# One graph-attention layer: word copies two gathers behind, last rounds without look-ahead, late-stage loads moved to SyncE

## The edit

In the half stage the word copy of a step is that of item i+3 in place of i+4, while the gather of the step is still that of item i+5. In both attention stages the last round is written out after the loop, and leaves out all work for items that do not exist; the loop runs over the rounds between, so at least three rounds are run in place of two. The loads in `early` are issued by SyncE at the end of its first stage, `w1T` last, and are awaited at the end of the full stage. In the feed-forward stage ScalarE computes the first weights of the parts (`shares(0)`) behind two of the weight splits in place of four.

```diff
@@ project_and_list, SyncE
+            sp.wait_ge(kv_done, NG * 2 * TG)
+            for dst, src in early:
+                sp.dma_start(dst, src).then_inc(early_in, 16)
             for b in range(2):
                 sp.wait_ge(q_out[b], stored(b))
                 sp.wait_ge(kv_out[b], stored(b))
@@ project_and_list, GpSimd
             pool.wait_ge(late_out, 16 * 3)
-
-            pool.wait_ge(kv_done, NG * 2 * TG)
-            for dst, src in early:
-                pool.dma_start(dst, src).then_inc(early_in, 16)
-            pool.wait_ge(early_in, 16 * len(early))
@@ project_and_list, VectorE
-            link(dve.tensor_scalar(need[:, 0:2], need[:, 0:2], 2.0, None, op0=ALU.max))
+            link(dve.tensor_scalar(need[:, 0:2], need[:, 0:2], 3.0, None, op0=ALU.max))
             link(dve.tensor_copy(rounds[:, 0:2], need[:, 0:2]))
-            link(dve.tensor_scalar(rounds[:, 2:4], need[:, 0:2], -1.0, None, op0=ALU.add))
+            link(dve.tensor_scalar(rounds[:, 2:4], need[:, 0:2], -3.0, None, op0=ALU.add))
@@ attend
-        def each_step(engine, step, count):
+        def each_step(engine, step, last):
 
             for b in range(NB):
                 step(Item(0, b))
-            with engine.Fori(1, count) as k:
+            with engine.Fori(1, last) as k:
                 for b in range(NB):
                     step(Item(k, b))
-
-        REC_AHEAD, KV_AHEAD, WORDS_AHEAD, Q_AHEAD = NB + 2, NB - 1, 4, R3
+            for b in range(NB):
+                step(Item(last, b), NB - 1 - b)
+
+        def follows(n, rest):
+
+            return rest is None or n <= rest
+
+        REC_AHEAD, KV_AHEAD, WORDS_AHEAD, Q_AHEAD = NB + 2, NB - 1, 3 if alone else 4, R3
@@ attend, SyncE
-            def step(it):
-                load_q(it.ahead(Q_AHEAD))
+            def step(it, rest=None):
+                if follows(Q_AHEAD, rest):
+                    load_q(it.ahead(Q_AHEAD))
...
-                if not alone:
+                if not alone and rest is None:
                     load_rec(it.ahead(REC_AHEAD))
...
+            for semaphore, value in landed:
+                sp.wait_ge(semaphore, value)
@@ attend, GpSimd
-            def step(it):
+            def step(it, rest=None):
                 if alone:
-                    take_words(it.ahead(WORDS_AHEAD))
-                    load_kv(it.ahead(KV_AHEAD))
+
+                    if follows(WORDS_AHEAD, rest):
+                        take_words(it.ahead(WORDS_AHEAD))
+                    if follows(KV_AHEAD, rest):
+                        load_kv(it.ahead(KV_AHEAD))
...
-            take_words(Item(0, WORDS_AHEAD - 1))
-            each_step(pool, step, count)
+            if not alone:
+                take_words(Item(0, WORDS_AHEAD - 1))
+            each_step(pool, step, last)
@@ attend, TensorE
-            def step(it):
-                keysT(it.ahead(3), 0)
+            def step(it, rest=None):
+                if follows(3, rest):
+                    keysT(it.ahead(3), 0)
                 for n in range(TU):
                     probT(it, n)
-                if TU > 1:
+                if TU > 1 and follows(3, rest):
                     keysT(it.ahead(3), 1)
-                scores(it.ahead(2))
+                if follows(2, rest):
+                    scores(it.ahead(2))
                 values(it)
@@ feed_forward, ScalarE
-            for i in range(ready(1) - 1):
+            split(0)
+            split(1)
+            shares(0)
+            for i in range(2, ready(1)):
                 split(i)
-            shares(0)
-            split(ready(1) - 1)
@@ layer
+        largest = early.pop()
         early += [(vec[:, n, :], a[name].rearrange("(a o) -> a o", a=1).broadcast_to([P, D]))
-                  for n, name in enumerate(("bo", "g1", "be1", "b2", "g2", "be2"))]
+                  for n, name in enumerate(("bo", "g1", "be1", "b2", "g2", "be2"))] + [largest]
```

More of the change, by code:

```diff
@@ L82, in wait_alone, with project_and_list @@
         engine.sem_inc(passed, 1)
-def project_and_list(nc, a, q_tab, kv_tab, cell_tab, rec_tab, it_tile, it_reset, it_rec, half_tile, half_rec, it_last, rounds, early, zero):
+def project_and_list(nc, a, q_tab, kv_tab, cell_tab, rec_tab, it_tile, it_reset, it_rec, half_tile, half_rec, it_last, rounds, early, early_in, zero):
     with ExitStack() as ctx:
@@ L174, in project_and_list @@
         b_in, c_in = sem("b_in"), sem("c_in")
-        early_in, zero_set = sem("early_in"), sem("zero_set")
+        zero_set = sem("zero_set")
         x_in = [sem(f"x_in_{b}") for b in range(2)]
@@ L704, in _, with attend @@
                 decode(k)
-def attend(nc, CK, kv, spread, q_tab, kv_tab, rec_tab, it_tile, it_rec, it_reset, count_of, most, ctx_out, ident_in, which_in):
+def attend(nc, CK, kv, spread, landed, q_tab, kv_tab, rec_tab, it_tile, it_rec, it_reset, count_of, most, ctx_out, ident_in, which_in):
     KEYS = CK * P
@@ L803, in use @@
                 return self.k * (NB // n) + (self.b // n + 1)
-        def each_step(engine, step, count):
+        def each_step(engine, step, last):
             for b in range(NB):
                 step(Item(0, b))
-            with engine.Fori(1, count) as k:
+            with engine.Fori(1, last) as k:
                 for b in range(NB):
                     step(Item(k, b))
-        REC_AHEAD, KV_AHEAD, WORDS_AHEAD, Q_AHEAD = NB + 2, NB - 1, 4, R3
+            for b in range(NB):
[3 more added lines that the diff above has]
+        REC_AHEAD, KV_AHEAD, WORDS_AHEAD, Q_AHEAD = NB + 2, NB - 1, 3 if alone else 4, R3
         @block.sync
         def _(sp):
-            count = sp.value_load(count_of[0], min_val=2, max_val=most)
+            count = sp.value_load(count_of[0], min_val=3, max_val=most)
+            last = sp.value_load(count_of[1], min_val=0, max_val=most - 3) + 2
             def load_rec(it):
@@ L862, in _ @@
                     load_rec(Item(0, b))
-            each_step(sp, step, count)
-            last = sp.value_load(count_of[1], min_val=1, max_val=most - 1)
+            each_step(sp, step, last)
             store(Item(last, NB - 1))
@@ L869, in _ @@
                 sp.wait_ge(spread_in, 16 * len(spread))
+            for semaphore, value in landed:
+                sp.wait_ge(semaphore, value)
             for b in range(0 if alone else NB):
-                wait_alone(sp, passed, (rec_in[b], count * 16 + 16 * len(range(b, REC_AHEAD, NB))))
+                wait_alone(sp, passed, (rec_in[b], last * 16 + 16 * len(range(b, REC_AHEAD, NB))))
             for b in range(R3):
-                wait_alone(sp, passed, (q_in[b], count * (NB // R3 * 16) + (16 * len(range(b, Q_AHEAD, R3)))))
+                wait_alone(sp, passed, (q_in[b], count * (NB // R3 * 16)))
         @block.gpsimd
         def _(pool):
-            count = pool.value_load(count_of[0], min_val=2, max_val=most)
+            count = pool.value_load(count_of[0], min_val=3, max_val=most)
+            last = pool.value_load(count_of[1], min_val=0, max_val=most - 3) + 2
             def gather(out, src, index, **bounds):
@@ L903, in take_words @@
                 pool.tensor_copy(words[it.b % R3][:, :, :], kv[it.b][:, 0:CK, bass.ds(KVW + tile, WORDS)].bitcast(I32)).then_inc(words_done, 1)
-            def step(it):
+            def step(it, rest=None):
                 if alone:
-                    take_words(it.ahead(WORDS_AHEAD))
-                    load_kv(it.ahead(KV_AHEAD))
-                else:
-                    load_kv(it.ahead(KV_AHEAD))
-                    take_words(it.ahead(WORDS_AHEAD))
-            assert WORDS_AHEAD == KV_AHEAD - 1
+                    if follows(WORDS_AHEAD, rest):
+                        take_words(it.ahead(WORDS_AHEAD))
+                    if follows(KV_AHEAD, rest):
+                        load_kv(it.ahead(KV_AHEAD))
+                else:
+                    if follows(KV_AHEAD, rest):
+                        load_kv(it.ahead(KV_AHEAD))
+                    if follows(WORDS_AHEAD, rest):
+                        take_words(it.ahead(WORDS_AHEAD))
             if alone:
@@ L921, in _ @@
                     take_words(Item(0, b - 2))
-            take_words(Item(0, WORDS_AHEAD - 1))
-            each_step(pool, step, count)
+            if not alone:
+                take_words(Item(0, WORDS_AHEAD - 1))
+            each_step(pool, step, last)
             for b in range(NB):
-                wait_alone(pool, passed, (kv_in[b], count * (16 * CK) + 16 * CK * len(range(b, KV_AHEAD, NB))))
+                wait_alone(pool, passed, (kv_in[b], count * (16 * CK)))
         @block.tensor
@@ L930, in _ @@
             pe.wait_ge(init, 3)
-            count = pe.value_load(count_of[0], min_val=2, max_val=most)
+            last = pe.value_load(count_of[1], min_val=0, max_val=most - 3) + 2
             def keysT(it, u):
@@ L1011, in _ @@
                     scores(Item(0, b))
-            each_step(pe, step, count)
+            each_step(pe, step, last)
         @block.scalar
@@ L1016, in _ @@
```

(41 more changed lines are left out.)

## What the kernel has to compute

```python
def _L0_gnn_ref(h, adj, Wq, bq, Wk, bk, Wv, bv, Wo, bo, W1, b1, W2, b2, ln1_g, ln1_b, ln2_g, ln2_b):
    D_MODEL = 512; N_HEADS = 8; D_K = 64; D_FF = 2048; N = 4096; EPS = 1e-05
    mask = adj.astype(jnp.float32) + jnp.eye(n, dtype=jnp.float32)
    q = (h @ Wq.T + bq).reshape(n, N_HEADS, D_K)
    k = (h @ Wk.T + bk).reshape(n, N_HEADS, D_K)
    v = (h @ Wv.T + bv).reshape(n, N_HEADS, D_K)
    scores = jnp.einsum('nhd,mhd->hnm', q, k) / jnp.sqrt(jnp.float32(D_K))
    scores = jnp.where(mask[None, :, :] == 0, jnp.float32(-1000000000.0), scores)
    attn = jax.nn.softmax(scores, axis=-1)
    ctx = jnp.einsum('hnm,mhd->nhd', attn, v).reshape(n, D_MODEL)
    attn_out = ctx @ Wo.T + bo
    h1 = _layer_norm(h + attn_out, ln1_g, ln1_b)
    ff = jax.nn.relu(h1 @ W1.T + b1) @ W2.T + b2
    h2 = _layer_norm(h1 + ff, ln2_g, ln2_b)
    return h2
```

## Where the time went without the edit

| What | Value |
|---|---|
| median of 3 runs (lowest, highest) | 2108.7 us (2107.89, 2109.37) |
| profiled execution, its own time | 2103.88 us |
| span of its profile | 2102.2 us |
| TensorE busy over the span | 1877.2 us, 89% |
| GpSimd busy over the span | 446.2 us, 21% |
| loads in `early` issued | 327.3 to 331.8 us |
| `w_w1T` (4 MB), issue to landing | 20.0 us |
| `vec` (six of 256 KB), issue to landing, median | 19.7 us |
| first gathers of the half stage, of keys | 355.4 us (list), 361.3 us |
| first gather of the full stage | 622.1 us |
| last matmuls of the full stage end | about 1203.3 us |
| first matmul of the feed-forward stage | 1224.2 us |

### Profiler output for the unedited kernel

The page is one execution under the profiler, slowest core; times in us unless marked ns, Lnnn a source line. Parts: engine busy times, 40 slices in busy tenths (PEclk is TensorE's granted clock), DMA queues, the critical chain, the costliest instruction groups (busy, mean ns, idle before and its releaser), DMA issues. The chain is left out here.

```text
span 2102.2 us, 52139 instructions
## 1 busy us (share of the span) xinstructions
PE 1877.2 (89%) x16530; PEld 1556.9 (74%) x16530; DVE 1310.4 (62%) x3370; ACT 946.1 (45%) x2141; POOL 446.2 (21%) x583
## 2 busy tenths in 40 slices
PE   5999992766637999999999859999999999999997
PEld 4777761554535777777777748888888888888886
DVE  7988873333315777777777776555555555555553
ACT  3222223433325777777877744333333333333332
POOL 0334332222224444444544400000000000000000
PEclk9999996766658999999999969999999999999999
DMA  9999945343339999998899521111111111111100
GB/s 379 390 409 367 355 145 200 102 129 113 97 95 314 300 310 291 318 296 280 273 312 310 171 64 38 38 39 41 41 41 41 41 41 41 41 41 41 41 10 21
DMA packets 170831, 347.42 MB, mean 165 GB/s; under 512 B 41900, under 2 KB 107836, under 8 KB 162064
## 3 DMA queue, kind: packets, MB, share of 16 engines
q0 software_dynamic: 47840, 159.87, 23.2%
q1 hardware_dynamic: 106960, 157.36, 21.7%
q10 hardware_dynamic: 15968, 29.41, 3.9%
HBM read 314.97 MB, written 60.31 MB: 179 GB/s over the span
## 5 line engine op out<-in xcount | busy, mean ns | idle before, releaser
L1350 PE MATMUL ff_hid_ps<-ff_hT,ff_high 128*128 128x256 f32 x2048 | 374.9, 283 | 1.7 <-DVE ff_hT L1543 1.7
L1350 PEld LDWEIGHTS ff_hid_ps<-ff_hT,ff_high 128*128 128x128 f32 x2048 | 322.3, 189 | 9.2 <-DVE ff_hT L1543 2.1
L1366 PE MATMUL ff_w_ps<-ff_high,ff_hid 128*128 128x512 f32 x1024 | 322.9, 396 | 0.0
L1023 ACT ACTIVATE att_kT<-att_tr_ps 128x512 f32<-128x512 f32 x291 | 176.3, 606 | 320.4 <-PE att_tr_ps L941 320.4
L941 PE MATMUL att_tr_ps<-att_ident,kv 128*128 128x128 f32 x1164 | 204.2, 302 | 113.2 <-DMA kv<-kv_tab,att_pick 78.0
L1431 ACT ACTIVATE it_tile<-ff_hid_ps,ff_b 128x256 f32<-128x256 f32 x256 | 107.4, 471 | 438.4 <-PE ff_hid_ps L1350 438.4
L880 POOL DMA_INDIRECT kv<-kv_tab,att_rec x250 | 252.8, 1011 | 190.3 <-issue 119.1
L1350 PE MATMUL ff_hid_ps<-ff_hT,rest_w1T 128*128 128x256 f32 x1024 | 290.2, 283 | 0.0
L1104 DVE TENSOR_REDUCE att_gmax<-att_s_ps 128x4 f32<-128x1024 f32 (+1 forms) x166 | 179.7, 1083 | 134.9 <-ACT att_s L1037 78.9
L1591 DVE TENSOR_TENSOR ff_hid<-it_tile,ff_hid 128x512 fp32r<-128x512 f32 x128 | 88.3, 690 | 256.1 <-ACT ff_hid L1434 253.1
L1037 ACT ACTIVATE att_s<-att_s_ps,att_negm 128x256 f32<-128x256 f32 (+1 forms) x656 | 241.7, 474 | 0.0
(11 more groups left out here) (272 smaller groups left out, 2729.9 us busy)
## 6 DMA issues: line engine op xcount, KB each, us to landing
qkv_adj<-in_adj_tab SPq DMA_DIRECT2D x64, 1024.0 KB, 9.3
att_qT<-q_tab SPq DMA_DIRECT2D x168, 128.0 KB, 2.1
ctx_items<-att_left SPq DMA_DIRECT2D x120, 132.0 KB
kv_tab<-qkv_kv ACTq DMA_DIRECT2D x6, 2056.0 KB, 22.9
qkv_x<-in_xT ACTq DMA_DIRECT2D x8, 1024.0 KB, 12.7
it_reset<-in_x SPq DMA_DIRECT2D x16, 512.0 KB, 3.4
it_rec<-ctx_items SPq DMA_DIRECT2D x62, 132.0 KB, 2.7
ff_half<-ctx_items SPq DMA_DIRECT2D x61, 132.0 KB, 2.7
```

What stands on the lines that cost most here:

```text
L1023: act.activation(kT[it.b % R2][:, u * PAIRS:(u + 1) * PAIRS, :].rearrange("p c k -> p (c k)"), tr_ps[:, :], ACT.Copy)\
L1350: mm = pe.matmul(hid_ps[:, n % 2, j * RF:(j + 1) * RF], part(1, k)[:, i, f * P:(f + 1) * P], hT[l][:, i, :], start=(i, l, k) == todo[0], s ...
L1366: mm = pe.matmul(w2_ps[:, t, :], hid[l][:, n % RING, j * RF + t * P:j * RF + (t + 1) * P], part(2, k)[:, n * FB + j, :], start=start, stop ...
```

## Expected

The half stage was taken as bound by one gather in flight. Terms of 95, 12, 3, 6 and under 1 us made about 116 us, taken as 112 for contention, giving 1997 us, range 1978 to 2024.

## Timing with the edit

The edit saved 5.5% of the run time.

| | before | changed |
|---|---|---|
| median of 4 runs (lowest, highest) | 2109.03 us (2107.89, 2111.44) | 1991.88 us (1991.22, 1995.89) |
| ratio, 95% interval | | 0.9447, [0.9431, 0.9463] |
| profiled execution, its own time | 2103.88 us | 1995.89 us |
| span of its profile | 2102.2 us | 1993.9 us |

The kernel is 117 us faster by the medians, and the two profiled executions differ by 108.3 us. These two go by stage as follows; a stage is taken to begin with VectorE's first instruction in it.

The account below looks back on a forecast made before the run.

Parts of the forecast that it names:

- The pace of an item: Half stage: two overlapping gathers cut an item from 5.73 to about 3.1 us, 95 us over about 36 gathers.
- The premise that the clock would rise with the load: Half stage: a busier TensorE is granted nearly the whole clock, up from 0.73.
- The end of the half stage: Half stage's end: five gathers and the other look-ahead vanish behind the last item, worth 12 us.
- The drain itself: Half stage's end: the pipeline must still drain, 20 us of drain and landing taken off the saving.
- the old end: Half stage's end before the change: 5 intervals of 5.7 us plus the last landing of 4.4 us.
- The moved loads: First stage no longer waits 20 us for 4 MB behind its end; loads compete with first gathers; 6 us counted.
- ScalarE's order: Feed-forward stage: the order of ScalarE's splits gives under 1 us, since VectorE waits little for the shares.
- the end of the full stage: Full attention stage's end: the change gives some 3 us.
- contention: Whole sum: the gain of about 116 us is taken as 112 us to allow for contention.
- The other side: Half stage: 4 MB load delays first gathers 20 us, TensorE stays at slow clock, 2115 us; chance of slower 0.02.

## Afterwards

### Why the prediction was right in its total, and where its steps were not

**The main cause.** The half stage of attention ran with one indirect gather in flight, since GpSimd, in order, waited for a gather to land before it issued the next. Copying the words two gathers behind let two overlap, and a half item fell from 5.73 to 3.11 us. Between the first gather of keys and that of the last real item the traces differ by 92.2 us. With the word copy alone put back the kernel took 2089.7 us against 1991.9 us. With the word copy left three items ahead, as changed, but the gather pulled in to four, so that one was in flight, it took 2091.6 us (one run): it is the overlap, not the timing of the words.

**The pace of an item.** The forecast was a bound of 2.9 us by the halved gather cycle, about 3.1 us with TensorE next in line, and 95 us in all. Measured were 3.11 us and 92.2 us. The premise that the clock would rise with the load held: from 0.73 to 1.00 granted, and TensorE's own work for a half item fell from 3.5 to 2.5 us. Without that, TensorE's 3.5 us alone would be longer than the 3.11 us reached; this is argued from the two figures, no run held the clock down. A third gather in flight brought only 2.91 us an item (1981.8 us in all), with GpSimd then waiting for TensorE to free a buffer: the bound is by now shared between gather and compute.

**The end of the half stage.** This term was forecast at 12 us and was undersized: from the gather of the last real item to the next stage 39.2 us became 19.8 us, and with the word copy put back it was 20.9 us, so leaving the look-ahead out of the last round is worth 18 to 19 us. The drain itself was forecast right (20 us, measured 19.8). The error was mostly in the old end, forecast as 28.5 us of gathers and 4.4 us of landing, 33 us (less 20 us that is 12.9, put down as 12), where the trace has 30.0 us from the gather of the last real item to the last gather, and 9.2 us from that gather's issue to the next stage: the hand-over between stages stood in no term of the sum, though the new drain contained it.

**The moved loads.** This step failed. It was forecast that starting the half stage without waiting for 6.5 MB would gain 6 us against some contention. The stage was entered 10.8 us earlier (343.0 for 353.8 us), but the first gather of keys came 2.0 us later (363.4 for 361.3). SyncE issues the 4 MB of `w1T` at 341.9 us, in place of 327.3 us on GpSimd: it starts on the loads only behind its store of the records (337.1 us), and has `w1T` last of eight. And among the half stage's first acts is to load a 64 KB identity on the same engine's queue, which landed after 14.1 us, at 359.3 us, just behind the 4 MB (359.1 us); with the loads put back on GpSimd it landed after 2.0 us. The Trainium skill, page "DMA: Bandwidth & Descriptors", section "Queues, rings and completion order", says that on each DMA engine the descriptors of a queue are taken in ring order, while different queues take turns; that agrees with the identity at 14.1 us against 6.5 us for the list gather issued in the same moment by GpSimd. With the loads put back the kernel took 1992.4 us against 1991.9 us, no different within the spread of the runs. The wait had only changed its name, from the end of one stage to the first small load of the next.

**The full stage and ScalarE's order.** 3 us were forecast for the end of the full stage, and this term was undersized too. From the first gather of the last real item to the next stage it took 30.4 us before and 24.9 us in the changed kernel, 5.5 us less; in the five other traces with the shortened last round it was 25.0 to 25.4 us. The whole stage differs by 0.7 us only because the part up to that gather took 564.6 us in place of 559.8 in the profiled execution. That part took 558.7 to 565.7 us over the six traces of the same code, so its 4.8 us are not put down to the change; what makes it differ is open. Under 1 us was forecast for ScalarE's order in the feed-forward stage. The stage's first matmul came 15.6 us after its start in place of 15.9 us; the whole stage took 893.8 to 895.9 us in the six traces with the new order and 893.9 us before, so no effect beyond that spread shows, and no run had the order alone.

**The sum.** 95 us for the pace, 12 for the end of the half stage, 3 for that of the full stage, 6 for the loads and under 1 for ScalarE's order gave 116, taken down to 112 for contention, and so 1997 us, 5 us from the measured 1991.9. The measured sum by the traces is 92.2 + 19.4 + 0.7 less 2.0 at the start and 2.0 in the last stage, 108.3 us; by the medians it is 117 us. The profiled execution before was 5 us below its median and that of the changed kernel 4 us above, so the medians lie that much further apart. The end of the half stage was 7 us too small and the moved loads 8 us too large, and the two cancelled: the pace was forecast rightly, but that the total came so close was partly luck. Whether contention cost the 4 us taken off for it, no run shows.

**The other side.** It was argued that the 4 MB might delay the first gathers by 20 us, with TensorE left at the slow clock. The first half of that was nearly true (16.6 us of wait for the constants), but it replaced a wait as long; the second did not come: the granted clock was 0.50 from 363 to 380 us, when the first gathers were landing, and 0.99 from 380 to 400 us already.

### What to carry to other kernels

Where one in-order engine both waits for a transfer's data and issues the next transfer, the distance in items between the two is the number of transfers in flight, as long as buffers are free: here six buffers were there all along, with one gather moving. A distance of one gave 5.6 to 5.7 us an item, two 3.11 us, and three 2.91 us, where the wait had passed to a free buffer. Look for a cycle that equals latency plus a little, with every engine partly idle and a low DMA share, and see whether the granted TensorE clock can rise with the pace, as it did here from 0.73 to 1.00; then the next bound has to be priced at the higher clock.

A load that is taken out of a stage's closing wait is not off the path if the next stage's first small loads are issued behind it on the same queue; look at what the next stage asks for first. And work ahead for items that do not exist is paid for at a stage's end: here 18 to 19 us where the gathers ran one at a time, and 5.5 us in the full stage.

### What was not expected of the hardware

- A 64 KB load issued by SyncE 3.3 us after a 4 MB one, on the same queue, took 14.1 us to land against 2.0 us without the 4 MB ahead of it; an indirect gather issued by GpSimd at the same time took 6.5 us against 2.7 us. Both suffer, the one on the same queue far more.
- Advancing the half stage's first gather by 11.5 us (the 4 MB load moved behind it) left the time at 1990.8 us: the 128 KB q loads beside it took 8.0 us in the median against 3.5 us, three gathers 8.7 to 9.1 us against 4.5, and TensorE was idle 5.95 us once, of which q is the only input left to explain the last 4.2 us.
- Two gathers in flight each landed in 4.5 us median against 4.4 us for one alone, with the core's DMA traffic at 233 GB/s in place of 120 (400 to 440 us): the overlap was nearly free.
